# Side work and maxima in one ring of four PSUM banks, weighted sums of two steps in one visit

## What was changed

The banks pM (three) and pW (one) become one ring of four, which turns, swaps and side groups take in the order of TensorE's program; a group waits for the one four places before it. In the head and the tail, side groups use the score banks as before, and one ring bank. VectorE does its part of a side group behind the turns of the third head of a step, and not behind all turns. The weighted sums of two steps are made in one visit, in every even step. `probs` has eleven slots instead of seven, `qst` three instead of four.

```diff
-    KSLOTS, QSLOTS, PSLOTS = 7, 4, 7
-    SBANKS, MBANKS = 3, 3
+    KSLOTS, QSLOTS, PSLOTS = 7, 3, 11
+    SBANKS, RING, SIDE_AFTER = 3, 4, 2
...
+    ring_use = ring_groups(head_first) + [("turn", 0, k) for k in range(n_turns(0))] + [("swap", 0)]
+    ring_use += ring_groups(head_last)
+    for s in range(NS):
+        for h in range(G):
+            ring_use += [("turn", *use) for use in turns_after(s, h)]
+            if h == 1 and side[s]:
+                ring_use += [("side", *side[s])]
+        ring_use += [("swap", step_swap[s])] if step_swap[s] else []
+    ring_use += ring_groups(tail_groups)
+    use_no = {x: i for i, x in enumerate(ring_use)}
...
-        pM = es.enter_context(nc.psum_tensor("pM", [P, MBANKS, CH], F32))
-        pW = es.enter_context(nc.psum_tensor("pW", [P, CH], F32))
+        pM = es.enter_context(nc.psum_tensor("pM", [P, RING, CH], F32))
...
-            b = bank_of[number[g]]
-            return pW[:, :] if b == 0 else pS[:, b - 1, :]
+            b = in_s_bank[number[g]]
+            return pM[:, use_no[("side", *g)] % RING, :] if b == 0 else pS[:, b - 1, :]
...
+        def need_ring_bank(eng, x):
+
+            i = use_no[x] - RING
+            if i >= 0 and ring_use[i][0] == "turn":
                 eng.wait_ge(max_free, turns_to[i + 1])
+            elif i >= 0 and ring_use[i][0] == "swap":
+                eng.wait_ge(mT_ok, ring_use[i][1] + 1)
             elif i >= 0:
-                eng.wait_ge(mT_ok, bank_use[i][1] + 1)
+                need_empty(eng, ring_use[i][1:])
...
-                if prev_user[number[g]] is not None:
+                if in_s_bank[number[g]] == 0:
+                    need_ring_bank(pe, ("side", *g))
+                elif prev_user[number[g]] is not None:
                     need_empty(pe, order[prev_user[number[g]]])
...
-                    if h == 2 and s:
+                    if h == 2 and s and s % 2 == 0:
+                        weighted(s - 2)
                         weighted(s - 1)
                 if step_swap[s]:
                     swap_max(step_swap[s])
+            weighted(NS - 2)
             weighted(NS - 1)
...
-                for use in step_turns[s]:
-                    max_turn(*use)
+                for h in range(G):
+                    for use in turns_after(s, h):
+                        max_turn(*use)
+                    if h == SIDE_AFTER and side[s]:
+                        side_op(side[s])
...
-                if side[s]:
-                    side_op(side[s])
```

More of the change, by code:

```diff
@@ L154, in turns_after @@
         return t[(len(t) * h + G - 1) // G:(len(t) * (h + 1) + G - 1) // G]
[L157 to L164, removed]
     head_first, head_last = pre_groups(0) + pre_groups(1)[:2], [("gamma",)] + pre_groups(1)[2:4]
@@ L177, in preln_layer @@
     NHEAD, NTAIL0 = len(head_groups), len(order) - len(tail_groups)
-    bank_of, prev_user, emptied = [], [], []
+    in_s_bank, prev_user, emptied = [], [], []
     last = {}
@@ L181, in preln_layer @@
         b = i % (1 + SBANKS) if i < NHEAD else (i - NTAIL0) % (1 + SBANKS) if i >= NTAIL0 else 0
-        bank_of.append(b)
-        prev_user.append(last.get(b))
+        in_s_bank.append(b)
+        prev_user.append(last.get(b) if b else None)
         last[b] = i
@@ L186, in preln_layer, with ring_groups @@
         emptied.append((e, 1 + sum(READS_LAST[q[0]] == e for q in order[:i])))
+    def ring_groups(groups):
+        return [("side", *g) for g in groups if in_s_bank[number[g]] == 0]
+    ring_use = ring_groups(head_first) + [("turn", 0, k) for k in range(n_turns(0))] + [("swap", 0)]
[8 more added lines that the diff above has]
+    use_no = {x: i for i, x in enumerate(ring_use)}
+    turns_to, ready_to = [0], [0]
+    for use in ring_use:
+        turns_to.append(turns_to[-1] + (use[0] == "turn"))
+        ready_to.append(ready_to[-1] + (use[0] != "side"))
     splits = [g for g in order if g[0] in "kq"]
@@ L353, in max_bank @@
         def max_bank(x):
[L354 to L359, removed]
+            return pM[:, use_no[x] % RING, :]
+        def need_ring_bank(eng, x):
+            i = use_no[x] - RING
+            if i >= 0 and ring_use[i][0] == "turn":
                 eng.wait_ge(max_free, turns_to[i + 1])
+            elif i >= 0 and ring_use[i][0] == "swap":
+                eng.wait_ge(mT_ok, ring_use[i][1] + 1)
             elif i >= 0:
-                eng.wait_ge(mT_ok, bank_use[i][1] + 1)
+                need_empty(eng, ring_use[i][1:])
         def den_rows(c):
@@ L905, in max_turn @@
                 x = ("turn", u, k)
-                need_max_bank(pe, x)
+                need_ring_bank(pe, x)
                 N = CH if i < c else (t + 1) * P
@@ L956, in _ @@
             for g in head_groups:
-                if bank_of[number[g]] > 0:
+                if in_s_bank[number[g]] > 0:
                     need_empty(pe, g)
@@ L1074, in max_turn @@
                     dve.wait_ge(nm_ok, u - 1)
-                dve.wait_ge(max_ready, use_no[x] + 1)
+                dve.wait_ge(max_ready, ready_to[use_no[x] + 1])
                 dst = pm[:, u % 2, h * TPC + t, i:i + 1]
@@ L1088, in negate @@
                 if u >= 1:
-                    dve.wait_ge(max_ready, use_no[("swap", u - 1)] + 1)
+                    dve.wait_ge(max_ready, ready_to[use_no[("swap", u - 1)] + 1])
                 nc.vector.tensor_reduce(nm[:, :], pm[:, u % 2, :, 0:units[u][0] + 1], AX.X, ALU.max, negate=True)\
```

## The program it belongs to

```python
x = x + attn(_layernorm(x), Wq, bq, Wk, bk, Wv, bv, Wo, bo)
x = x + ffn(_layernorm(x), w1, w2, w3)
# attn: 16 heads of 16
scores = einsum('bhqd,bhkd->bhqk', q, k) / sqrt(16)
scores = scores + slopes[h] * arange(1 - s, 1)
scores = where(tril, scores, finfo.min)
ctx = einsum('bhqk,bhkd->bhqd', softmax(scores), v);  return ctx @ Wo + bo
# ffn: _bitlinear(x, w) = x @ clip(round(w / (mean|w| + 1e-8)), -1, 1).T
return _bitlinear(sigmoid(_bitlinear(x, w1)) * _bitlinear(x, w2), w3)
```

## The kernel as it stood

| | |
|---|---|
| time, median of 3 | 697.68 us (695.25 to 704.3) |
| the profiled execution | 701.53 us, span 698.6 us |
| granted TensorE clock | 0.972 of full |
| TensorE busy | 644.3 us (92%) |
| VectorE busy | 469.8 us (67%) |
| ScalarE busy | 373.5 us (53%) |
| GpSimd busy | 119.8 us (17%) |
| chain that ended last | PE 79%, DVE 11%, issue 3%, DMA 3%, ACT 2% |
| its largest lines | scores (L928) 20%, weighted sums (L941) 19%, turns (L908) 18% |

### One profiled run, no edit

One profiled execution on the slowest core, in us unless ns is written; L12 is line 12 of the kernel. 1 busy time (PEld: TensorE's weight loads), 2 busy tenths in 40 slices (PEclk: granted clock), 3 DMA queues, 4 the chain that ended last, 5 costly groups with the idle time before them and its releaser, 6 DMA issues.

```text
span 698.6 us, 10974 instructions
## 1 busy us (share of the span) xinstructions
PE 644.3 (92%) x3710; PEld 373.3 (53%) x3710; DVE 469.8 (67%) x1189; ACT 373.5 (53%) x770; POOL 119.8 (17%) x148
## 2 busy tenths in 40 slices
PE   1788898999999989999999999999999999899997
PEld 1444554546465555455555565555454555456486
DVE  4377858767876866668787778778778787511076
ACT  2424454664564435656655545466576675486621
POOL 5485000041021111320001212003100000031200
PEclk9969988999999999999999999999999999999999
DMA  8665564465131312543221131136131120011000
GB/s 247 179 161 152 138 142 108 95 198 140 32 77 33 92 32 69 177 124 79 62 72 39 32 91 33 47 90 164 44 76 33 47 64 0 2 41 40 1 16 30
DMA packets 26635, 57.64 MB, mean 83 GB/s; under 512 B 4756, under 2 KB 14484, under 8 KB 22996
## 3 DMA queue, kind: packets, MB, share of 16 engines
q1 hardware_dynamic: 26580, 56.95, 31.5%
HBM read 41.87 MB, written 14.80 MB: 81 GB/s over the span
## 4 chain that ended last, share of the span: by engine, by line
PE 79%; DVE 11%; issue 3%; DMA 3%; ACT 2%; SPq 1%; POOL 1%; POOLq 0%; DVEq 0%; ACTq 0%
PE pS L928 20%; PE pO L941 19%; PE pM L908 18%; PE pW L883 5%; DVE pm L1078 3%; PE pW L829 3%; PE pW L892 3%; DVE pM L1081 2%; PE pS L931 2%; PE pW L869 2%; PE pW L835 2%; PE pS L892 1%; DMA qst<-mT 1%; PE pS L829 1%; PE pS L883 1%
## 5 line engine op out<-in xcount | busy, mean ns | idle before, releaser
L775 ACT ACTIVATE probs<-pS 128x512 f32<-128x512 f32 (+3 forms) x640 | 312.9, 536 | 259.9 <-PE pS L931 127.8
L1078 DVE TENSOR_REDUCE pm<-pM 128x1 f32<-128x512 f32 x384 | 243.9, 683 | 70.5 <-PE pM L908 69.8
L908 PE MATMUL pM<-kst,qst 126*128 126x512 f32 (+3 forms) x640 | 244.0, 408 | 17.6 <-DVE pm L1081 7.7
L928 PE MATMUL pS<-qst,kst 128*128 128x512 f32 (+3 forms) x640 | 255.4, 416 | 4.0 <-DMA qst<-mT 3.3
L928 PEld LDWEIGHTS pS<-qst,kst 128*128 128x128 f32 x640 | 121.7, 193 | 138.2 <-ACT probs L775 112.1
L1081 DVE CUSTOM_DVE_ANT_0 pM<-pM,mask 128x128 f32<-128x128 f32 (+3 forms) x256 | 120.7, 514 | 72.0 <-PE pM L908 71.1
L941 PE MATMUL pO<-probs,vals 128*17 128x512 f32 (+3 forms) x1280 | 151.1, 543 | 0.0
L908 PEld LDWEIGHTS pM<-kst,qst 126*128 126x128 f32 x640 | 124.4, 199 | 49.7 <-DVE pm L1081 16.9
L931 PE MATMUL pS<-maskb,identb 128*128 128x128 bf16 x256 | 59.5, 234 | 0.0
L632 POOL TENSOR_TENSOR rstd<-ve,mhalf 128x4 f32<-128x4 f32 (+1 forms) x9 | 8.5, 945 | 240.5 <-DVE ve L994 240.4
L941 PEld LDWEIGHTS pO<-probs,vals 128*17 128x17 f32 x1280 | 21.4, 95 | 42.4 <-issue 31.8
(11 more groups left out here) (145 smaller groups left out, 425.1 us busy)
## 6 DMA issues: line engine op xcount, KB each, us to landing
kst<-parts SPq DMA_DIRECT2D x40, 512.0 KB
parts<-qk_hl SPq DMA_DIRECT2D x32, 256.0 KB, 3.0
qst<-parts SPq DMA_DIRECT2D x32, 256.0 KB, 4.3
ctx_dram<-ctx_raw SPq DMA_DIRECT2D x15, 256.0 KB, 4.7
xin<-in_L_attn_x SPq DMA_DIRECT2D x5, 512.0 KB, 5.4
out<-work SPq DMA_DIRECT2D x8, 256.0 KB, 2.2
work<-ctx_dram SPq DMA_DIRECT2D x7, 256.0 KB
work<-rden_dram SPq DMA_DIRECT2D x7, 256.0 KB
```

What stands on the lines that cost most here:

```text
L775: nc.scalar.activation(probs[:, n % PSLOTS, q0:CH], pS[:, n % SBANKS, q0:CH], ACT.Exp)\
L908: pe.matmul(max_bank(x)[:, 0:N], qst[0:R_MAX, u % QSLOTS, h, t * P:(t + 1) * P], kst[0:R_MAX, n % KSLOTS, h, 0:N], start=True, stop=True). ...
L928: ins = pe.matmul(pS[:, n % SBANKS, q0:CH], kst[0:R_END, sl, h, b:b + P], qst[0:R_END, u % QSLOTS, h, q0:CH], start=True, stop=not is_diag ...
L1078: nc.vector.tensor_reduce(dst, bank, AX.X, ALU.max).then_inc(max_free, 1)
```

## Measured

Faster: a run takes 2.8% less time than it did.

| | before | after |
|---|---|---|
| time, median | 697.68 us | 679.64 us (676.16 to 680.95) |
| ratio of after to before | | 0.972 (95% interval 0.967 to 0.977) |
| profiled span | 698.6 us | 677.3 us |
| TensorE busy | 644.3 us | 617.9 us |
| TensorE not busy (span less busy) | 54.3 us | 59.4 us |

A forecast was written before the change was run, and what follows sets the result against it. The prediction took TensorE, busy for 644.3 of 698.6 us, to set the end. From 697.7 us it took 20 for fewer visits and 3 for the ring and added 5 for longer bursts: about 680 us, between 668 and 692.

The forecast's parts named there:

- fewer visits to the weighted sums: On TensorE, 80 double visits replace 160 single ones; saved entries, exits and perhaps filling give 15 to 24 us, counted as 20.
- the ring: The fourth bank returns part of the 17.6 us that the maxima idle TensorE; counted as 3 us saved.
- longer bursts between visits: Eight scores and eight maxima run between visits; VectorE becomes the limit where it has side work too; 5 us lost.
- so on the path: The whole saving from fewer visits lies on TensorE, which sets the end, so all 15 to 24 us shorten the time.
- the way to a slower kernel that the prediction named: 77 side groups holding ring banks until read stop the maxima behind them, 0.5 us each: 38 us, giving 718 us; slower 0.06.
- The slots: Three query slots should cost nothing: a query load lands in a median of 4.3 us, under two steps ahead at the shortest.

## Looking back

### Why the time was forecast right and the reasons were wrong

The forecast, 680 us in a range of 668 to 692, holds the measured 679.64 us. The sum behind it does not hold: it took 20 us off for fewer visits to the weighted sums and 3 us for the ring, and put 5 us on for longer bursts between visits. That the number came out is luck. A term that was missing, 13.7 us, and a ring that gave more than 3 us stand where the visits were counted, which on balance gave nothing.

**The main cause is the place of VectorE's side work.** The change moves VectorE's part of a side group from behind all maxima of a step to behind those of the third head. That move alone takes the kernel from 697.39 to 683.72 us (ratio 0.984, 0.976 to 0.993), and the whole change with only this move undone, in 71 of the 77 steps with side work, takes 703.68 us (1.008). The prediction had no term for it. TensorE's program has the weighted sums behind the third head, so VectorE gets no new maximum for over a microsecond there; in the kernel before it idled 0.59 us in such a pause with a ready side operand standing behind the awaited maximum in its program. The Trainium skill, "TensorE: Matmul & The Clock Gate", section "Architectural detail: the array is 16× 32×32, not 1× 128×128", states that VectorE takes its queue strictly in order; the trace agrees, with that 0.59 us. VectorE's idle time for maxima, over both forms of the operation, falls from 142.5 us (70.5 + 72.0) to 124.6 us (64.4 + 60.2) with the move alone.

**The visits' saving was real, but reached the end only in steps without side work.** The prediction took 15 to 24 us for 80 fewer entries and exits of the weighted sums and said that all of it lies on TensorE, so on the path. The size held as TensorE's work: busy time of the sums fell from 151.1 to 134.9 us. The step that failed is "so on the path". Double visits alone take 700.56 us (1.003, interval 0.9995 to 1.0068), and in no combination with the other parts did they gain: 1.008 beside 1.006 with the ring and the old place, 0.992 beside 0.984 with the early place on the old banks, 0.972 beside 0.967 with both (the intervals overlap in all three). The traces of the last three chunks, cut into pairs of steps from the sums of one even step to those of the next, show why: with the ring and the early place, double visits save 4.7 us in the 33 pairs without side work (193.2 to 188.5 us in all) and lose 11.3 us in the 38 pairs with it (312.9 to 324.2 us). On the old banks, alone, they save in neither (200.5 to 200.6 and 327.0 to 328.2 us).

**The longer burst was named and priced too low.** Eight scores and eight maxima between visits, against a maximum of 683 ns on VectorE, were to cost 5 us, in the steps where VectorE has side work too. Those are the steps where it cost time. With the ring, the early place and both visits of two steps in the even step, but not merged, the kernel takes 701.28 us, where the same with a visit in each step takes 675.9 us, and in the last three chunks 22.0 us of the difference lie in pairs of steps with side work. Merging the visits takes 21.6 us off again (701.28 to 679.64 us). One reading is that VectorE's pause is missing from the odd steps, so that the early place helps only every second time; this was not tried by itself, and in the kernel with 701.28 us one visit also stands a head earlier.

**The ring gave more than the 3 us of the sum, and only with the early place.** With it, the ring takes the time from 683.72 to 675.9 us and the ratio from 0.984 to 0.967, 8 us by the medians and 12 us by the ratios, which come from different sets of runs. Without it, the kernel with the ring is slower than the one before (702.51 us, 1.006), because maxima then wait behind unread side groups (23.9 us of TensorE's time). This is the way to a slower kernel that the prediction named, side groups that hold a ring bank and stop the maxima behind them, and it comes true when the place is not moved; the 38 us that it was given were too much.

**The slots** cost nothing, as forecast: 697.25 us, ratio 0.999.

**How the profile misled.** TensorE was busy for 97 to 99% of long stretches, and the sum took every microsecond of its work for time. The records overlap: a matmul lasts 0.40 us and the next starts after 0.235, so a start that slips by less than the difference leaves no idle time in the record. The Trainium skill, "Perfetto Trace Analysis", section "Identifying the Most-Contended Engine", says that the share of matmul busy time is not a good measure of how close a kernel is to the least time possible; the runs agree: with the double visits alone the weighted sums were busy 16.6 us less, TensorE as a whole 5.9 us less, and the time stayed. What told was the order of the work on VectorE, off the critical engine at 67%.

### What to carry to other kernels

Where one engine feeds another that works strictly in program order, place the second engine's other work in the pauses of the first: find in the timeline where it idles for an input while a ready operation stands behind it in its program. Before counting an operation saved on a nearly full engine as time, see whether the engines that it feeds can take the faster stream, and price every line of a diff, a moved call too. When a forecast comes out right, take the parts apart all the same: here three of the four parts gave nothing alone or needed the fourth.

### What the runs showed of the hardware

- Going from full-width matmuls to the 17-column weighted sums in 32-row strips and back costs about 0.19 us (0.32 and 0.34 us to the next start for 0.235), and a visit of two steps takes 1.84 us where two of one step take 1.96.
- The granted clock differs between executions, and not with the speed of the kernel alone. Between 60 and 100 us its mean was 0.87 in the kernel before: it was at the lower level (0.50 of full, 1.2 GHz) from 90 to 95 us, soon after TensorE had idled 1.8 and 1.1 us (up to 82.92 and 89.14 us). With the early place alone it was 1.00 (2.4 GHz all through), with idle times of 1.1 us twice in the same stretch (up to 80.38 and 86.58 us). But it was also 1.00 in the kernel with the visits split by one head, which is no faster than the one before, and 0.96 in the fastest, the ring with single visits. Over the span it was 0.972 and 0.985 in the first two, that is by estimate 19.6 us ((1 - 0.972) x 698.6) and 10.2 us of clock lost. So up to 9 of the 18.8 us between these two profiles may be clock and not wait; for the whole change it is 3 of 21 us (0.976 of 677.3 us). Executions at a like clock show that most of the early place's gain is not clock: at 0.985 the kernel before took 693.52 us and that with the early place 681.82 and 682.42 us; at 0.973 and 0.970 they took 703.27 and 690.38 us.
